# Cross attention: TensorE's steps without loops, one eviction a step, part of the normalising on GpSimd

### What does this kernel compute?

```python
q = (x @ Wq + bq).reshape(1, B * N, H, hd)
kv = (cond @ Wkv + bkv).reshape(1, -1, 2, H, hd)
k, v = (kv[:, :, 0], kv[:, :, 1])
...
q = _fq_sym(q, axis=-1)
k = _fq_sym(k, axis=-1)
v = _fq_sym(v, axis=2)
attn = jnp.einsum('bhqd,bhkd->bhqk', q, k)
attn = jax.nn.softmax(attn.astype(jnp.float32), axis=-1)
attn = _fq_unsigned(attn, axis=-1)
out = jnp.einsum('bhqk,bhkd->bhqd', attn, v)
out = jnp.transpose(out, (0, 2, 1, 3)).reshape(B, N, C)
return out @ Wp + bp
```

### What does the change do?

TensorE's program for the cross attention is generated without loops: each of the 224 steps has instructions of its own, with fixed addresses and wait values. The two groups of transposed tiles have a fixed PSUM bank each, and ScalarE takes both banks with one activation of 960 32-bit words a step, after the first part of the exponential, where it took two. The two smallest parts of the normalising that read no PSUM move from VectorE to GpSimd: the sum of the two partial denominators (GpSimd's step 2 of the next head) and the product with the value scale (its step 5). VectorE keeps the reciprocal (step 3) and the product with it (step 4). The order of the groups of tiles stays as it was.

```diff
--- before.py
+++ after.py
@@ -934,14 +934,15 @@
         TB = 8
         PAD = TILES * P
         FLIGHTS = ((15, 24), (24, 47))
-        TURN_AT = ((0, 1), (1, 1))
-        EVAC_AT = ((0, 1), (0, 1))
+        TURN_AT = (0, 1)
+        EVAC_PART = 0
+        ORDER = (0, 1, 2, 3, 4, 5)
         NT = len(TURN_AT)
         LN255 = float(np.log(255.0))
         VB = 6
         VFIRST = 6
         VPARTS = -(-TILES // VB)
-        NORM = 3
+        NORM = (2, 3, 4, 5)
 
         kT = sb("kT", [3 * HD, 2, KEYS], BF16)
         qs = sb("qs", [3 * HD, 2, ROWS], BF16)
@@ -960,7 +961,7 @@
         ps_s = pb("ps_s", [P, 2, GB, 512])
         ps_t = pb("ps_t", [P, 2, TB * P], BF16) if NT else None
         ps_o = pb("ps_o", [P, 2, 512])
-        s = {n: sem("s_" + n) for n in "nsq pad qk copy top bias exp T eva pv chain norm vf vn vr held_sp held_pool held_act".split()}
+        s = {n: sem("s_" + n) for n in "nsq pad qk copy top bias exp T eva pv den rden on norm vf vn vr held_sp held_pool held_act".split()}
         s_kq = [sem("s_kq0"), sem("s_kq1")]
         s_fly = [[sem(f"s_fly{par}{part}") for part in range(len(FLIGHTS))] for par in range(2)]
         VCUTS = (0, 12, 24, 36, TILES)
@@ -980,10 +981,6 @@
 
             return [i for i in range(NB) if FLIGHTS[flight][0] <= EDGES[i] < FLIGHTS[flight][1]]
 
-        def bank(par, i):
-
-            return (NT * par + i) % 2
-
         block = ctx.enter_context(nc.Block())
 
         def never(n, least):
@@ -1017,7 +1014,7 @@
                 sp.wait_ge(s["exp"], NEXP * n + part_of(carried(flight)[-1]) + 1)
                 sp.sem_inc(s["held_sp"], 1)
                 if not never(n, 2):
-                    sp.wait_ge(s["pv"], NB * (n - 2) + carried(flight)[-1] + 1)
+                    sp.wait_ge(s["pv"], NB * (n - 2) + ORDER.index(carried(flight)[-1]) + 1)
                 sp.sem_inc(s["held_sp"], 1)
                 lo, hi = FLIGHTS[flight]
                 sp.dma_start_transpose(et[:, par, lo:hi, :], e[:, par, lo * P:hi * P]).then_inc(s_fly[par][flight], 16)
@@ -1116,7 +1113,26 @@
                 pool.tensor_scalar(bias[:, par:par + 1], shift[:, par:par + 1], LN255, None, ALU.add)\
                     .then_inc(s["bias"], 1)
 
+            def total(h, hp):
+
+                if not never(h, 1):
+                    pool.wait_ge(s["rden"], h)
+                pool.wait_ge(s["exp"], NEXP * RT * (h + 1))
+                both = sums[:, hp, :].rearrange("p (t n) -> p t n", n=NEXP)
+                pool.tensor_tensor(den[:], both[:, :, 0], both[:, :, 1], ALU.add).then_inc(s["den"], 1)
+
+            def scale(h):
+
+                pool.wait_ge(s["on"], h + 1)
+                pool.tensor_tensor(xo[:, :, ds(h * HD, HD)], on[:],
+                                   svr[:, ds(h * HD, HD)].unsqueeze(1).broadcast_to([P, RT, HD]), ALU.mult)\
+                    .then_inc(s["norm"], 1)
+
             def step(n, t, hp, k, n2):
+                if t == NORM[0] and not never(2 * k + hp, 1):
+                    total(2 * k + hp - 1, 1 - hp)
+                if t == NORM[3] and not never(2 * k + hp, 1):
+                    scale(2 * k + hp - 1)
                 if not last_head(hp, k):
                     if VFIRST <= t < VFIRST + VPARTS:
                         values(2 * k + hp + 1, 1 - hp, t - VFIRST)
@@ -1130,97 +1146,80 @@
             for piece in range(VPARTS):
                 values(0, 0, piece)
             each_step(pool, step)
+            total(H - 1, 1)
+            scale(H - 1)
 
         @block.tensor
         def _(pe):
-            def products(n, g, t, hp, k):
-
-                if g == 0 and isinstance(t, int) and t == 0:
-                    pe.wait_ge(s_kq[hp], 16 * ND * (k + 1))
+            def products(n, g):
+
+                h, t = n // RT, n % RT
+                if g == 0 and t == 0:
+                    pe.wait_ge(s_kq[h % 2], 16 * ND * (h // 2 + 1))
                 later(pe, s["copy"], SG * n + g - 1)
                 for b in range(GB):
-                    ins = pe.matmul(ps_s[:, g % 2, b, 0:MW], qs[:, hp, ds(t * P, P)],
-                                    kT[:, hp, g * GW + b * MW:g * GW + (b + 1) * MW], start=True, stop=True)
+                    ins = pe.matmul(ps_s[:, g % 2, b, 0:MW], qs[:, h % 2, t * P:(t + 1) * P],
+                                    kT[:, h % 2, g * GW + b * MW:g * GW + (b + 1) * MW], start=True, stop=True)
                 ins.then_inc(s["qk"], 1)
 
             def turn(n, i, par):
 
                 pe.wait_ge(s["exp"], NEXP * n + part_of(i) + 1)
-                if not never(n, (1 - i) // NT + 1):
-                    pe.wait_ge(s["eva"], NT * n + i - 1)
+                if n >= 1:
+                    pe.wait_ge(s["eva"], n)
                 for j in group(i):
                     at = (j - EDGES[i]) * P
-                    ins = pe.transpose(ps_t[:, bank(par, i), at:at + P], e[:, par, j * P:(j + 1) * P].bitcast(BF16), identb[:])
+                    ins = pe.transpose(ps_t[:, i, at:at + P], e[:, par, j * P:(j + 1) * P].bitcast(BF16), identb[:])
                 ins.then_inc(s["T"], 1)
 
-            def attend(n, i, t, par, hp, k, n2):
-
+            def attend(n, i):
+
+                h, t, par = n // RT, n % RT, n % 2
                 if i < NT:
-                    pe.wait_ge(s["eva"], NT * n + i + 1)
+                    pe.wait_ge(s["eva"], n + 1)
                 for flight in range(len(FLIGHTS)):
                     if i == carried(flight)[0]:
-                        pe.wait_ge(s_fly[par][flight], 16 * (n2 + 1))
+                        pe.wait_ge(s_fly[par][flight], 16 * (n // 2 + 1))
+                if i == ORDER[0] and t == 0:
+                    pe.wait_ge(s["vr"], VPARTS * (h + 1))
+                    if h >= 2:
+                        pe.wait_ge(s["norm"], h - 1)
                 for j in group(i):
                     rows = P if j < TILES - 1 else REST
-                    ins = pe.matmul(ps_o[:, hp, ds(t * HD, HD)], et[0:rows, par, j, :].bitcast(FP16),
-                                    vh[0:rows, hp, j * HD:(j + 1) * HD], start=(j == 0), stop=(j == TILES - 1))
+                    ins = pe.matmul(ps_o[:, h % 2, t * HD:(t + 1) * HD], et[0:rows, par, j, :].bitcast(FP16),
+                                    vh[0:rows, h % 2, j * HD:(j + 1) * HD], start=(j == EDGES[ORDER[0]]),
+                                    stop=(j == EDGES[ORDER[-1] + 1] - 1))
                 ins.then_inc(s["pv"], 1)
 
-            def step(n, t, par, hp, k, n2, last=False):
-                at_end = isinstance(t, int) and t == RT - 1
-                at_start = isinstance(t, int) and t < 2
-                nxt = (0, 1 - hp, k + hp) if at_end else (t + 1, hp, k)
-                old = (t - 2 + RT, par, 1 - hp, k + hp - 1) if at_start else (t - 2, par, hp, k)
-                if isinstance(t, int) and t == 1:
-                    pe.wait_ge(s["vr"], VPARTS * (2 * k + hp + 1))
-                    if not never(2 * k + hp, 2):
-                        pe.wait_ge(s["norm"], 2 * k + hp - 1)
+            for g in range(SG):
+                products(0, g)
+            for n in range(H * RT):
                 for g in range(SG):
-                    if not last:
-                        products(n + 1, g, *nxt)
-                    for i in range(g * NB // SG, (g + 1) * NB // SG):
-                        if not never(n, 2):
-                            attend(n - 2, i, *old, n2 - 1)
-                    for i, (slot, lag) in enumerate(TURN_AT):
-                        if slot == g and not never(n, lag):
-                            turn(n - lag, i, (par + lag) % 2)
-
-            def head(k, hp):
-                h = 2 * k + hp
-                def at(t, n2, par):
-                    step(RT * h + t, t, par, hp, k, n2, last=last_head(hp, k) and isinstance(t, int) and t == RT - 1)
-                for t in (0, 1):
-                    at(t, RT // 2 * h, t)
-                with pe.Fori(0, RT // 2 - 2) as m:
-                    for par in range(2):
-                        at(2 * m + 2 + par, RT // 2 * h + m + 1, par)
-                for t in (RT - 2, RT - 1):
-                    at(t, RT // 2 * h + RT // 2 - 1, t % 2)
-
-            for g in range(SG):
-                products(0, g, 0, 0, 0)
-            all_heads(pe, head)
-            n = H * RT
-            for i in range(NB):
-                for j, (_, lag) in enumerate(TURN_AT):
-                    if j == i and lag == 1:
-                        turn(n - 1, j, 1)
-                attend(n - 2, i, RT - 2, 0, 1, H // 2 - 1, n // 2 - 1)
-            for i in range(NB):
-                attend(n - 1, i, RT - 1, 1, 1, H // 2 - 1, n // 2 - 1)
+                    if n < H * RT - 1:
+                        products(n + 1, g)
+                    if n >= 2:
+                        attend(n - 2, ORDER[g])
+                    for i, slot in enumerate(TURN_AT):
+                        if slot == g and n >= 1:
+                            turn(n - 1, i, 1 - n % 2)
```

(54 more changed lines are left out.)

### What did one profiled run look like?

One profiled execution on the slowest core, in us unless ns is written; L12 is line 12 of the kernel. 1 busy time (PEld: TensorE's weight loads), 2 busy tenths in 40 slices (PEclk: granted clock), 3 DMA queues, 4 the chain that ended last, 5 costly groups with the idle time before them and its releaser, 6 DMA issues. The chain is left out here.

```text
span 3014.8 us, 72112 instructions
## 1 busy us (share of the span) xinstructions
PE 2455.1 (81%) x22697; PEld 1396.7 (46%) x22704; DVE 2460.4 (82%) x5508; ACT 2173.6 (72%) x2956; POOL 617.9 (20%) x1482
## 2 busy tenths in 40 slices
PE   5999997989999478878778878788787787876997
PEld 2333333434444145545545545455455455543775
DVE  5888887866666489989999989989899899957344
ACT  5777784123333389999989989989899899974442
POOL 0000000012222232332333223322333233210000
PEclk9999997899999689999999999989899889987999
DMA  6000000124434489999989989989899889971001
GB/s 186 2 2 2 1 2 2 49 76 119 111 103 121 91 161 172 168 169 167 172 157 177 178 151 170 180 159 170 155 177 174 156 166 184 184 190 39 1 0 49
DMA packets 1114555, 353.72 MB, mean 117 GB/s; under 512 B 1074842, under 2 KB 1088906, under 8 KB 1114276
## 3 DMA queue, kind: packets, MB, share of 16 engines
q1 hardware_dynamic: 1114276, 350.69, 59.2%
HBM read 75.03 MB, written 39.90 MB: 38 GB/s over the span
## 5 line engine op out<-in xcount | busy, mean ns | idle before, releaser
L1264 DVE TENSOR_SCALAR_CACHE_REDUCE p_sc<-p_ps_s 128x1000 f32<-128x1000 f32 x1344 | 1517.0, 1194 | 106.4 <-PE p_ps_s L1142 105.1
L1238 ACT ACTIVATE p_e<-p_sc,p_bias,q_scales 128x3072 uint16<-128x3072 f32 x448 | 1291.7, 2884 | 112.7 <-POOL p_bias L1116 106.1
L1142 PE MATMUL p_ps_s<-p_kT,p_qs 96*128 96x500 bf16 x2688 | 861.3, 404 | 356.3 <-DVE p_sc L1264 297.8
L1165 PEld LDWEIGHTS p_ps_o<-p_vh,p_et 128*128 128x128 f16 (+1 forms) x10528 | 473.7, 98 | 349.3 <-issue 70.8
L1165 PE MATMUL p_ps_o<-p_vh,p_et 128*128 128x32 f16 (+1 forms) x10528 | 477.4, 178 | 5.5 <-DMA p_et<-p_e 5.5
L1142 PEld LDWEIGHTS p_ps_s<-p_kT,p_qs 96*128 (+1 forms) x2688 | 170.6, 101 | 475.7 <-DVE p_sc L1264 313.2
L1153 PE MATMUL p_ps_t<-identb,p_e 128*128 128x128 bf16 x3360 | 290.7, 234 | 19.1 <-issue 15.2
L1222 ACT ACTIVATE p_et<-p_ps_t 128x512 int32<-128x512 int32 x448 | 226.3, 553 | 25.9 <-PE p_ps_t L1153 25.9
L783 POOL TENSOR_TENSOR p_kd<-p_kd,p_part 125x512 f32<-125x512 f32 x48 | 55.5, 1156 | 899.6 <-ACT p_part L835 899.6
L489 PE MATMUL p_ps_u<-p_pair,p_w 128*64 128x448 f32 x896 | 217.2, 584 | 21.8 <-DVE p_pair L320 18.4
L1153 PEld LDWEIGHTS p_ps_t<-identb,p_e 128*128 128x128 bf16 x3360 | 214.8, 104 | 21.3 <-issue 17.4
(11 more groups left out here) (180 smaller groups left out, 2848.8 us busy)
## 6 DMA issues: line engine op xcount, KB each, us to landing
k_parts_T<-p_kTs SPq DMA_DIRECT2D x96, 187.5 KB, 5.7
p_kT<-k_parts_T SPq DMA_DIRECT2D x96, 187.5 KB, 3.0
p_ctxT<-in_ctxT SPq DMA_DIRECT2D x24, 500.0 KB, 4.0
v_rows<-p_vf SPq DMA_DIRECT2D x48, 250.0 KB
p_vf<-v_rows SPq DMA_DIRECT2D x48, 192.0 KB, 3.3
p_et<-p_e SPq DMA_TRANSPOSE x448, 5.3
p_qs<-q_ints_T SPq DMA_DIRECT2D x48, 112.0 KB, 2.4
p_xa<-in_x SPq DMA_DIRECT2D x4, 896.0 KB, 9.3
```

Of the source, the lines that this page charges most:

```text
L1142: ins = pe.matmul(ps_s[:, g % 2, b, 0:MW], qs[:, hp, ds(t * P, P)], kT[:, hp, g * GW + b * MW:g * GW + (b + 1) * MW], start=True, stop=True)
L1165: ins = pe.matmul(ps_o[:, hp, ds(t * HD, HD)], et[0:rows, par, j, :].bitcast(FP16), vh[0:rows, hp, j * HD:(j + 1) * HD], start=(j == 0), s ...
L1238: act.activation(e[:, par, lo:hi], sc[:, par, lo:hi], ACT.Exp, bias=bias[:, par:par + 1], scale=sq[:].rearrange("p h t -> p (h t)")[:, ds( ...
L1264: dve.tensor_scalar(sc[:, par, g * GW:(g + 1) * GW].rearrange("p (b n) -> p b n", b=GB), ps_s[:, g % 2, :, 0:MW], 1.0, None, ALU.mult, ALU ...
```

### How fast was the old version?

| | |
|---|---|
| median of 3 runs | 3014.67 us (3004.98 to 3030.41) |
| profiled execution | 3016.61 us, span 3014.8 us |
| VectorE (DVE) busy | 2460.4 us, 82% |
| TensorE (PE) busy | 2455.1 us, 81% |
| ScalarE (ACT) busy | 2173.6 us, 72% |
| GpSimd (POOL) busy | 617.9 us, 20% |
| DMA queues, transposes and loads | 59.2% of 16 engines' span |
| cross attention, first to last VectorE copy | 1033.4 to 2662.6 us |

### Did it help?

New time over old: 0.9875, so faster.

| | before | after |
|---|---|---|
| median | 3014.12 us (3004.98 to 3030.41, 4 runs) | 2977.56 us (2970.8 to 2983.41, 4 runs) |
| profiled execution | 3016.61 us, span 3014.8 us | 2978.51 us, span 2976.7 us |
| first to last VectorE copy of the stage | 1628.1 us | 1589.7 us |
| granted clock, whole span | 0.924 | 0.927 |

The ratio is 0.9875, 95% interval 0.9842 to 0.9907: 1.25% faster, 36.6 us by the medians. The copies of the cross attention alone take 38.4 us less, which is all of the difference between the two profiled executions (38.1 us).

A forecast was written before the change was run, and what follows sets the result against it. VectorE sets the pace in cross attention, with copies every 1.12 us. Turns 55 us, normalising 12 us and loop overhead some 3 us give 3014.7 - 70 = 2945 us, range 2915 to 2985 us.

The forecast's parts named there:

- TensorE's clock: Cross attention: VectorE's short waits of 0.4 to 0.7 us where TensorE's lower clock slows score matmuls; some 35 us, to stay.
- seven such turns cost about 55 us: Cross attention, TensorE's outer loop, once in two heads: VectorE waits 4.18 and 3.67 us more; writing out removes this.
- The 12 us of normalising moved off VectorE: Cross attention: VectorE loses the value scaling, 9.3 us, and the sums of denominators, 2.7 us, to GpSimd: 12 us.
- 0.05 us a step, and yields nothing by itself: ScalarE, cross attention: one eviction for two saves perhaps 0.05 us of a 6.77 us step, without gain by itself.
- The 6.77 us: ScalarE's step in cross attention, taken as the shortest seen, against VectorE's 6.72 us; made ScalarE the next limit.
- The 3 us for loop overhead: Cross attention: some 3 us gained from loop overhead, added to the 55 and 12 us.
- The way to the other side: Fetching 224 written-out steps stalls 4 us in one of eight: 112 us against 70 gained, 3057 us; slower 0.07.

### Why the prediction came out half right

The prediction was 2945 us, 70 us less, with a range of 2915 to 2985 us; measured were 2977.6 us, 36.6 us less. The direction was right, the mechanism was there, the range held, and the gain was about twice too large.

**The main cause.** TensorE's outer loop over two heads turned six times in the stage, and at each turn TensorE stood still twice, for 4.3 to 4.6 and for 2.2 to 3.1 us, with VectorE, which sets the pace at 1.12 us a copy, waiting behind it: 45.6 us in all. Written out, TensorE has no such stop. With this part of the change alone the kernel took 2971.3 us beside 3010.9 us (ratio 0.9869, 0.9842 to 0.9896), as much as the whole change (0.9875); with all but this part it took 3001.0 us (0.9961). In the profiled executions the stage is 38.4 us shorter: 23.1 us at the turns, 9.6 us of normalising, 5.9 us of waits at TensorE's clock and 2.0 us at the start, less 2.2 us in small gaps.

**The term that was mis-sized: "seven such turns cost about 55 us".** The prediction added seven turns of 4.18 and 3.67 us. There were six, and their waits summed to 45.6 us. Far more weighed that the prediction took all of it as removed. VectorE's own program has the same loop over two heads, which turns at the same step and stops VectorE for 3.5 to 4.2 us. In the trace of before this stop can't be seen, since it lies inside the wait for TensorE; with TensorE's steps written out and VectorE's program as it was, it appears (16.5 us in all). After the whole change it stood alone, six times, 22.5 us, named "issue"; so the term was worth 45.6 - 22.5 = 23 us. That it is VectorE's loop was shown: with VectorE written out as well, all six were gone and the stage was 12 us shorter. That kernel took 2965.7 us (ratio 0.985, 0.9823 to 0.9877), and with all engines written out 2961.6 us (0.9826, 0.9799 to 0.9854).

**The 12 us of normalising moved off VectorE.** In the profile the operations do put 9.6 us less between copies (20.0 to 10.4; each overlaps its neighbours a little), so the term was nearly right as busy time. In the time of the finished kernel it doesn't show: with the sums and the value scale put back on VectorE the kernel took 2968.8 us, ratio 0.985 (0.9831 to 0.987), no slower than with them on GpSimd. In the traces it was given back in two places, in two kernels each. Where VectorE carries the four parts itself, its stops at the turns take 2.3 to 3.2 us and not 3.3 to 4.4 (about 16 against 23 us). And the waits put down to TensorE's clock were 27 to 28 against 37 to 45 us. Why the stops at the turns differ stays open, and so does the second difference: in the kernel after, 7.3 of its 36.9 us lie behind waits of TensorE for a transposing DMA, against 1.0 and 1.3 us in the two others, and these are single executions with mean granted clocks of 0.933 and 0.932 against 0.927 and 0.922. With TensorE's loops kept, single eviction and move together did gain 10 us.

**The single eviction.** "0.05 us a step, and yields nothing by itself" was right on both counts. From the first part of the exponential to the second, ScalarE takes 3.80 us in place of 3.85, and a step in which ScalarE doesn't wait 6.61 in place of 6.66 us. The 6.77 us that the prediction took for its shortest step contained waiting: ScalarE was less of a limit than it said. With two evictions and the rest of the change the kernel took 2974.0 us (ratio 0.9865, 0.9844 to 0.9886), the same.

**TensorE's clock, "some 35 us, and stay".** It stayed: 42.8 us before, 36.9 us after, in the profiled executions, of which 7.3 us lie behind waits for a transposing DMA that the kernel before did not have.

**The 3 us for loop overhead.** No row shows them: the small gaps outside the named places were 2.2 us before and 4.4 us after.

**The way to the other side, stalls in fetching written-out steps.** None appeared. The profile's row of the queue that fetches instructions grew by 57 packets and 0.93 MB; in the kernel before and in the kernel after it is

```profile
q8 instruction: 91, 1.49, 0.2%
```

```profile
q8 instruction: 148, 2.42, 0.3%
```

while the core's DMA engines were busy 1.00 of the time from 1033 to 2625 us (0.93 before), and no matmul of TensorE waited on its issue any more (its weight loads did, before as after; in the kernel after for 0.5 us at most). What did appear are the 14 waits of TensorE for transposing DMAs, 13.3 us, 2.65 us the longest; with 24 of them, 21.8 us, in the kernel with VectorE written out too, and none with all engines written out, they don't follow the amount of straight code. The Trainium skill, "Runtime: NRT & Kernel Launch", section "Instruction fetch mechanics", says both halves: instructions are fetched ahead in order, in blocks of 16 KiB, so that straight code is mostly hidden, and a taken branch whose target lies outside the two blocks held has to fetch it before going on. This case agrees with the first (2.42 MB in 148 packets is 16 KB each, without a stall), and with the second so far as TensorE's stops of 2.2 to 4.6 us stand at the turns of its loop over two heads and vanish with the loop. That they are fetches is not shown: the profile names no cause for them.

### What carries over to other kernels?

When the loops of several engines turn at the same step of the work, the stops at the turn can hide one another, as here. Taking out TensorE's stops was worth their 45.6 us less the 22.5 us of VectorE's; look in the program, not only in the trace, for what lies underneath, and write out the engine that sets the pace along with the one that it waits for. Work taken off the pacing engine counts only if a measurement of that part alone shows it: here 9.6 us less between the copies didn't show in the time.

### What did the runs show of the hardware that was not expected?

- A turn of the outer loop over two heads costs VectorE 2.3 to 4.4 us, and TensorE 2.2 to 4.6 us at each stop in the kernel before, while a turn of TensorE's inner loop over two steps showed no such stop. At the outer turn TensorE stopped twice, one time at the first product and again a few instructions further, among the transposes.
- How long it stopped depended on the rest of the program: the same six turns cost 45.6 us before, and 62.5 us with one eviction and a smaller VectorE program, though TensorE's loops were the same (TensorE's own stops were then 4.0 to 5.4 us).
- After a stop of 3.4 us TensorE ran at 1.2 GHz for about 6 us (score pairs of 1.02 us from 1353.9 to 1358 us, 0.59 us from 1360.5 us). The granted clock of this stretch was 0.50. VectorE waited 0.57 us on that account, behind the slot that also held eight transposes, for which TensorE took 1.87 us; the slots without transposes took it 1.12 to 1.20 us, against VectorE's 1.12.
- The granted clock differs between executions of one kernel, and the time follows it: the kernel with two evictions took 2985.6, 2975.3, 2972.6 and 2967.1 us at a mean granted clock of 0.922, 0.930, 0.934 and 0.935. Differences under 10 us between these kernels are of that size or smaller.
